# Token shift by DMA copies, one transpose for the x tile, and rearranged seams between the layers

**Trace summary.** The page is one execution under the profiler, slowest core; times in us unless marked ns, Lnnn a source line. Parts: engine busy times, 40 slices in busy tenths (PEclk is TensorE's granted clock), DMA queues, the critical chain, the costliest instruction groups (busy, mean ns, idle before and its releaser), DMA issues.

```text
span 3706.2 us, 119370 instructions
## 1 busy us (share of the span) xinstructions
PE 3417.7 (92%) x46324; PEld 2798.4 (76%) x46324; DVE 3076.3 (83%) x4952; ACT 2005.4 (54%) x3948; POOL 2753.6 (74%) x1889
## 2 busy tenths in 40 slices
PE   4776999998999998999998999998999998999998
PEld 3654788887788877788877788877788877788876
DVE  4887999985999985999985999985999985999985
ACT  2343566653566653566653566653566653566653
POOL 2333888883888883888883888883888883888882
PEclk8787999999999999999999999999999999999998
DMA  1001000001000001000001000001000001000000
GB/s 42 7 7 33 1 0 0 0 0 30 1 0 0 0 0 30 1 0 0 0 0 30 1 0 0 0 0 30 1 0 0 0 0 30 1 0 0 0 0 23
DMA packets 41696, 25.21 MB, mean 7 GB/s; under 512 B 18317, under 2 KB 40081, under 8 KB 40849
## 3 DMA queue, kind: packets, MB, share of 16 engines
q1 hardware_dynamic: 41616, 23.99, 2.3%
HBM read 21.88 MB, written 2.10 MB: 6 GB/s over the span
## 4 chain that ended last, share of the span: by engine, by line
PE 66%; DVE 13%; ACT 12%; issue 6%; POOL 1%; DVEq 1%; SPq 0%; DMA 0%; ACTq 0%; POOLq 0%
PE banks L574 48%; PE banks L706 10%; PE banks L695 7%; DVE t L1039 6%; ACT prob L486 6%; ACT sq L482 5%; PE banks L628 1%; DVE x_l L946 1%; DVE x_nm L933 1%; PE banks L819 1%; DVE xf L1055 0%; DVE x_v L923 0%; DVEq L1055 0%; PE banks L651 0%; DVE banks L1030 0%
## 5 line engine op out<-in xcount | busy, mean ns | idle before, releaser
L364 POOL TENSOR_TENSOR rinv<-rinv,neghalf 128x16 f32<-128x16 f32 x384 | 1123.5, 2926 | 31.9
L374 POOL TENSOR_TENSOR qk<-t,rinv 128x1024 f32<-128x1024 f32 x384 | 731.8, 1906 | 30.1
L478 ACT ACTIVATE sq<-banks 128x512 f32<-128x512 f32 x384 | 229.6, 598 | 923.9 <-PE banks L574 923.9
L574 PE MATMUL banks<-wqkv_hi,xs_hi 128*128 128x512 f32 (+1 forms) x1536 | 597.2, 389 | 29.7 <-DVE t L1039 15.4
L1024 DVE TENSOR_TENSOR t<-banks,tab 128x1024 f32<-128x1024 f32 x384 | 470.3, 1225 | 162.8 <-ACT sq L482 162.4
L356 POOL TENSOR_TENSOR sq<-sq 128x512 f32<-128x512 f32 x384 | 491.8, 1281 | 57.7 <-ACT sq L482 55.8
L574 PE MATMUL banks<-wqkv_hi,xs_lo 128*128 128x512 f32 (+1 forms) x1536 | 525.2, 342 | 0.0
L574 PE MATMUL banks<-wqkv_lo,xs_hi 128*128 128x512 f32 (+1 forms) x1536 | 524.8, 342 | 0.0
L1030 DVE TENSOR_TENSOR banks<-banks,tab 128x1024 f32<-128x1024 f32 x384 | 469.7, 1223 | 0.2
L1039 DVE TENSOR_TENSOR t<-banks,t 128x1024 f32<-128x1024 f32 x384 | 467.9, 1218 | 1.0
L706 PE MATMUL banks<-ident,qk 128*128 128x128 f32 x3072 | 437.8, 281 | 11.5 <-POOL qk L374 11.5
(11 more groups left out here) (125 smaller groups left out, 6605.0 us busy)
## 6 DMA issues: line engine op xcount, KB each, us to landing
wcur<-in_L_ffn_Wqkv_dram SPq DMA_DIRECT2D x6, 1536.0 KB, 6.4
wcur<-in_L_ffn_Wo_dram SPq DMA_DIRECT2D x6, 512.0 KB, 7.3
xr<-in_x_dram SPq DMA_DIRECT2D x4, 512.0 KB, 6.4
ctxs<-in_ctx_dram SPq DMA_DIRECT2D x32, 64.0 KB, 1.7
out_dram<-xr SPq DMA_DIRECT2D x8, 256.0 KB, 2.4
wcur<-in_L_ffn_W_dram SPq DMA_DIRECT2D x6, 341.0 KB
wcur<-in_L_ffn_W_dram SPq DMA_DIRECT2D x6, 128.0 KB
wcur<-in_L_ffn_b_dram SPq DMA_DIRECT2D x30, 0.5 KB
```

Source lines behind the costliest of these rows:

```text
L364: pool.tensor_tensor(rinv[:, k, :, :], rinv[:, k, :, :], neghalf[:, :].rearrange("p (a b) -> p a b", a=2), ALU.pow).then_inc(S("a_rinv"), 1)
L374: pool.tensor_tensor(qk[:, k, :, :, :], t1[:, k, :, :, :], rinv[:, k, :, :].unsqueeze(3).to_broadcast([P, 2, HH, DH]), ALU.mult).then_inc( ...
L478: act.activation(sq[:, k, 0, :, :], src[:, 0, :].rearrange("p (h d) -> p h d", d=DH), ACT.Square).then_inc(S("a_sq_q"), 1)
L574: return pe.matmul(dst, a, b, start=start, stop=stop, skip_group_check=True)
```

**Timings so far.**

| what | value |
|---|---|
| time, median of 3 runs | 3717.18 us (3715.82 to 3720.64) |
| the profiled execution: its time / its span | 3708.03 us / 3706.2 us |
| busy: TensorE, VectorE, GpSimd, ScalarE | 3417.7, 3076.3, 2753.6, 2005.4 us |
| chain of waits: TensorE, VectorE, ScalarE | 66%, 13%, 12% |
| four transposes of 128 x 128 in a row (L779) | 0.60 us |
| one feed-forward group, in the chain of waits (7.98 + 0.44) | 8.42 us |
| VectorE from the first statistics of a group (876.40) to the end of its normalisation (879.41 + 1.37) | 4.38 us |
| first Gelu table load in the last attention steps, in the chain | 1.28 us |
| a store of 256 KB, issue to landing | 2.4 us |
| from VectorE's sum `t` to the projection that needs its bank, a step with an x transposition (778.91 + 1.22 to 780.65) | 0.52 us |

**Reference program.**

```python
def shift_tokens(t):                      # half of the channels come from the token before
    a, s = jnp.split(t, 2, -1)
    s = jnp.pad(s, ((0, 0), (1, 0), (0, 0)))[:, :-1]
    return jnp.concatenate([a, s], -1)

x = x + tanh(g_xattn) * cross_attention(layernorm(x), ctx, ctx)     # 64 sequences of 64 tokens, 128 channels
h = layernorm(x)
for i in range(6):
    h = attn_layer(shift_tokens(h), Wqkv[i], q_scale[i], k_scale[i], Wo[i]) + h     # 16 heads of 64, local window
    h = ffn_layer(shift_tokens(h), ln_g[i], ln_b[i], W1[i], b1[i], W2[i], b2[i]) + h
return x + tanh(g_ffn) * h

# ffn_layer: layer norm over the shifted tokens, @ W1 + b1, a * gelu(gate), @ W2 + b2
# attn_layer: q and k normalised per head, times a table of rotary factors and q_scale or k_scale
```

**Patch.**

- `xc` (a shifted tile) and the new `fxs` (a shifted group) are written by DMA from `xf`: one transfer for the half that stays and one for each of two sequences for the half that moves. One buffer each; the copy of a tile waits for the transposition of the tile before (`a_xT`), that of a group for the normalisation of the group before (`f_xn`).
- The x tile is transposed by two transposes (128 and 64 columns) in place of two matmuls of 192 columns with shift matrices. ScalarE's copy to `xc` and TensorE's `shifted` are gone; VectorE reads `fxs` in place of PSUM.
- The rotary table is built in two pieces by VectorE in the last feed-forward group, from `scales` of its own; x tile 0 of the next layer is transposed, evacuated and split in that group too.
- In the last four attention steps the first group's statistics, normalisation and first two parts of `hidden` are listed one step earlier than before or moved in; the Gelu table is loaded one step later.
- The DMA queue's order is written out for a layer, weights included.

The diff, cut to its core:

```diff
                         load_mlp(wcur[0:hn, c + j:c + j + 1],
                                  b1[one, HID * n + h0:HID * n + h0 + hn].rearrange("l (p one) -> (l p) one", one=1))
                 load_mlp(wcur[HID - 256:HID - 255, C_W2 + 2 * DM:C_LN], b2[one, :])
+
+            def token_shifted(dst, src, loaded):
+
+                straight, moved = slice(0, DM // 2), slice(DM // 2, DM)
+                sp.dma_start(dst(slice(0, P), straight), src(slice(0, P), straight)).then_inc(loaded, 16)
+                for b in range(2):
+                    sp.dma_start(dst(slice(SEQ * b + 1, SEQ * b + SEQ), moved),
+                                 src(slice(SEQ * b, SEQ * b + SEQ - 1), moved)).then_inc(loaded, 16)
+
+            def shifted_tile(l, t):
+
+                hold(sp, S("a_xT"), l * TILES + t)
+                token_shifted(lambda p, d: xc[p, d],
+                              lambda p, d: xf[p, bass.ds(t + 1, 1), d].rearrange("p one d -> p (one d)"), xc_loaded)
+
+            def shifted_group(l, g):
+
+                hold(sp, S("f_xn"), l * GROUPS + g)
+                token_shifted(lambda p, d: fxs[p, :, d],
+                              lambda p, d: xf[p, bass.ds(GT * g + 1, GT), d], fxs_loaded)
+
+            def layer(l, last=False):
+
+                hold(sp, S("f_res"), l * GROUPS)
+                shifted_tile(l, 2)
+                hold(sp, S("f_y"), l * GROUPS)
+                load_mlp_weights(l)
+                with sp.Fori(3, TILES) as t:
+                    shifted_tile(l, t)
+                hold(sp, S("a_res"), l * OUTS + 2 * GT + 1)
+                shifted_group(l, 0)
+                if not last:
+                    hold(sp, S("a_y"), (l + 1) * OUTS)
+                    load_attn(l + 1)
+                hold(sp, S("tab_crossed"), l + 1)
+                hold(sp, S("tab_direct"), l + 1)
+                load_scales(l if last else l + 1)
+                hold(sp, S("a_res"), (l + 1) * OUTS)
+                with sp.Fori(1, GROUPS) as g:
+                    shifted_group(l, g)
+                hold(sp, S("f_res"), l * GROUPS + 1)
+                shifted_tile(l + 1, 0)
+                if not last:
+                    shifted_tile(l + 1, 1)
+
+            load_attn(0)
+            load_scales(0)
+            hold(sp, S("shifted_cleared"), 2)
+            hold(sp, S("x_out"), TILES)
+            shifted_tile(0, 0)
+            shifted_tile(0, 1)
+            with sp.Fori(0, DEPTH - 1) as l:
+                layer(l)
+            layer(DEPTH - 1, last=True)
             with sp.Fori(0, GROUPS) as g:
                 hold(sp, S("final_ready"), g + 1)
                 sp.dma_start(out_d[:, bass.ts(g, GT), :], xr[:, bass.ts(g, GT), :]).then_inc(stored, 16)
...
                     squares_q(l, s + 4, k % 2)
                 if within(i, k, 4):
                     squares_k(l, s + 4, k % 2)
+                if k in waiting:
...
                         act.activation(part, FX, ACT.Identity, scale=wcur[:, C_LN:C_LN + 1],
                                        bias=wcur[:, C_LN + 1:C_LN + 2]).then_inc(S(done), 1)
 
-                def first_group(k):
-                    if k == 2:
-                        act.wait_ge(wm_loaded, (l + 1) * 16 * MLP_DMAS)
-
...
-                with act.Fori(0, GROUPS - 1) as g:
+                def first_norm():
+                    act.wait_ge(wm_loaded, (l + 1) * 16 * MLP_DMAS)
+                    evac_xn(0)
+
+                def first_gelu():
+                    act.activation(gelu_first[:, :], ones[:, 0:1], ACT.Gelu)
+                    gelus(0, (0,))
+
+                run_steps(act, l, step, {2: first_norm, 3: first_gelu})
+                gelus(0, (1, 2))
+                evac_xn(1)
+                with act.Fori(1, GROUPS - 1) as g:
                     gelus(g)
                     evac_xn(g + 1)
                 gelus(GROUPS - 1)
+                evac_x(l + 1, 0, 0)
 
 
         @block.tensor
@@ -667,11 +716,11 @@
 
...
 
             def transpose_x(l, t):
-                pe.wait_ge(S("a_xc"), l * COPIES + t + 1)
-                mm(TB[0:64, 0, 0:XW], xc[:, 0:64], identw[:, :])
-                mm(TB[64:128, 0, 0:XW], xc[:, 64:128], shiftw[:, :]).then_inc(S("a_xT"), 1)
-
-            def project(l, t, par, half, dst):
+                pe.wait_ge(xc_loaded, (l * TILES + t + 1) * 16 * PARTS)
+                pe.transpose(TB[:, 0, 0:P], xc[:, :], ident[:, :])
+                pe.transpose(TB[:, 0, P:XW], xc[0:SEQ, :], ident[0:SEQ, 0:SEQ]).then_inc(S("a_xT"), 1)
...
 
 
                 pe.wait_ge(S("a_xhi"), l * TILES + t + 1)
@@ -681,6 +730,8 @@
                     return a[:, c:c + HH * DH]
 
                 for n, done in enumerate(("a_q", "a_k")):
+                    if n == 1 and res is not None:
+                        pe.wait_ge(S("f_res"), res)
...
-            def heads_out(n, half):
+            def heads_out(n, half, dst=Y):
 
                 pe.wait_ge(S("a_oT"), n)
                 for r in range(PAIRS):
                     c = C_WO + DM * (PAIRS * half + r)
-                    m = mm(Y, oT[:, r, :], wcur[:, c:c + DM], start=r == 0, stop=r == PAIRS - 1)
+                    m = mm(dst, oT[:, r, :], wcur[:, c:c + DM], start=r == 0, stop=r == PAIRS - 1)
                 m.then_inc(S("a_y"), 1)
 
-            def step(l, i, k):
+            def step(l, i, k, waiting):
                 s, n = 4 * i + k, l * UNITS + 4 * i + k + 1
 
                 transpose_p(n)
                 if within(i, k, 1):
                     transpose_qk(n + 1, (k + 1) % 2, n + 1)
-                heads_out(n - 1, (k + 1) % 2)
+                heads_out(n - 1, (k + 1) % 2, Y if within(i, k, 1) else YL)
                 if k % 2 == 0 and within(i, k, 4):
                     pe.wait_ge(S("a_qT"), n + 1)
                     transpose_x(l, 2 * i + k // 2 + 2)
+                if k in waiting:
+                    waiting[k][0]()
 
                 pe.wait_ge(S("a_probT"), n)
                 hold(pe, S("a_oT"), n - 1)
@@ -781,14 +834,15 @@
                 m.then_inc(S("a_otr"), 1)
                 if within(i, k, 2):
                     values(l, n + 1, (k + 2) // 2 % 2, k % 2)
-
+                elif waiting[k][1] is not None:
+                    waiting[k][1]()
+
+            transpose_x(0, 0)
             with pe.Fori(0, DEPTH) as l:
                 pe.wait_ge(wa_loaded, (l + 1) * 16 * ATTN_DMAS)
...
-                    mm(dst[:, :, 64:DM], shift[:, :], xg[:, :, 64:DM], start=False).then_inc(S("f_xs"), 1)
-
                 def transposed(g):
                     pe.wait_ge(S("f_xn"), l * GROUPS + g + 1)
+                    pe.wait_ge(S("f_xT"), l * GROUPS + g)
                     for t in range(GT):
                         m = pe.transpose(FX[:, P * t:P * t + P], fxn[:, t, :], ident[:, :])
                     m.then_inc(S("f_tr"), 1)
...
                             dst = banks[0:hn, 2 + 2 * j + a, :]
@@ -837,46 +886,45 @@
 
                     pe.wait_ge(S("f_res"), l * GROUPS + g)
                     for j, (_, hn) in enumerate(HJ):
-                        if j == 2 and meanwhile is not None:
+                        pe.wait_ge(S("f_h"), (l * GROUPS + g) * 3 + j + 1)
+                        if j == 1 and meanwhile is not None:
                             meanwhile()
-                        pe.wait_ge(S("f_h"), (l * GROUPS + g) * 3 + j + 1)
                         rows = hn + 1 if j == 2 else hn
                         for t in range(GT):
                             m = mm(FY[:, P * t:P * t + P], fhT[0:rows, j, P * t:P * t + P],
                                    wcur[0:rows, C_W2 + DM * j:C_W2 + DM * (j + 1)], start=j == 0 and t == 0, stop=j == 2)
                     m.then_inc(S("f_y"), 1)
 
-                def first_group(k):
-
-                    if k == 1:
-
-                        pe.wait_ge(S("a_sum"), (l + 1) * UNITS)
-                        shifted(0)
-                    if k == 2:
-                        transposed(0)
-
-                run_steps(pe, l, step, first_group)
-                heads_out((l + 1) * UNITS, 1)
-                hold(pe, wm_loaded, (l + 1) * 16 * MLP_DMAS)
-                hold(pe, S("w1_split"), l + 1)
-
+                def first_norm():
+
+                    pe.wait_ge(S("a_sum"), (l + 1) * UNITS)
+                    transposed(0)
+
+                def first_hidden():
+
+                    hold(pe, wm_loaded, (l + 1) * 16 * MLP_DMAS)
+                    hold(pe, S("w1_split"), l + 1)
+                    hidden(0, (0,))
+
+                def second_hidden():
+
+                    hold(pe, S("a_sub"), (l + 1) * UNITS)
+                    hidden(0, (1,))
+
+                run_steps(pe, l, step, {2: (first_norm, first_hidden), 3: (second_hidden, None)})
+                heads_out((l + 1) * UNITS, 1, YL)
+
+                hold(pe, S("a_oT"), (l + 1) * UNITS)
+                hidden(0, (2,))
+                transposed(1)
                 hold(pe, S("a_res"), (l + 1) * OUTS)
-
```

(132 more changed lines are left out.)

12 lines of the change are left out of this document (2 added, 10 removed).

**After the run.** Change in run time: +0.39%.

The changed kernel took 3727.93 us (median of 8 runs, 3726.74 to 3730.47) against 3712.13 us for the kernel before in the same comparison: ratio 1.0039, 95% interval 1.0029 to 1.005. It is slower by 0.4%.

A forecast was written before the change was run, and what follows sets the result against it. TensorE was taken to pace the kernel where the change acts, for most of an attention step and nearly all of a feed-forward group. 45 + 18 + 12 + 24 - 35 - 2 = 62 us saved gave 3655 us, range 3605 to 3700.

The forecast's parts named there:

- a copy that waits in the queue behind 2 MB of weights: Feed-forward group 1: its copy lands 11 us after the last output product, second group some 7 us late, five layers: 35 us lost.
- four gains: Forecast savings: attention transposes 45 us, feed-forward groups 18, end of a layer 12, last attention steps 24.
- The step that failed most: Last attention steps: normalisation and Gelu table load leave the chain, about 4 us a layer, 24 us in all.
- a loop of 7.9 us: Feed-forward groups: copy, statistics, GpSimd and normalisation take 7.9 us against 8.4; 0.5 saved for six groups and layers, 18 us.
- The x tile: Attention: two transposes take about 0.23 us where 0.48 passed before; 0.25 us saved, 30 tiles x 6 layers, 45 us.
- The layer's end: End of a layer: x tile 0 is ready in time; 3.0 us go, less 0.6 for a table piece, 2.4 x 5, 12 us.
- The first tile's copy: First tile: its DMA costs 2 us.
- the five terms: The parts of the forecast's sum, written there as 45 + 18 + 12 + 24 - 35 - 2 = 62 us.
- The strongest way to slower: Feed-forward groups: small DMA pieces exceed 5.5 us, loop 9.9 us, 54 us lost, attention transposes save little: 3735 us; slower 0.06.

**Why the prediction was wrong.**

**The outcome and its main cause.** A gain of 62 us was forecast, and the kernel became 0.4% slower (3727.93 against 3712.13 us). The largest loss is the DMA queue's order: the shifted copy of feed-forward group 1 is issued behind the next layer's attention weights and the six small loads of the scales, and VectorE stands 11.4 us for it after the last residual in five layers, but 4.7 us in the last, where nothing is loaded at that point. From the exponential of the last attention step to group 1 this costs 36 us in the five layers. With the copy of group 1 moved ahead of these loads alone the kernel took 3678.74 us, 49 us less and 0.95% under the kernel before. With that, a buffer for each group, the copies of groups 2 to 6 ahead of the loads as well and GpSimd's order changed it took 3637.06 us.

**This loss was foreseen, 35 us, as a copy that waits in the queue behind 2 MB of weights.** The size is right. Where the time goes was not said: of the 6.7 us between the two waits, 5.6 pass before the copy is issued, while the queue issues the eight loads (the six of the scales, 16 to 32 KB each, take 4.4 us), and the landing is some 1 us longer. The Trainium skill, "DMA: Bandwidth & Descriptors", section "Queues, rings and completion order", says that each DMA engine consumes its ring of a queue in order; the trace agrees, as the last small load lands at 855.72 us and the copy after it, by 856.5. What failed are four gains that were to pay for this loss.

**The step that failed most: that the last attention steps would lose the normalisation and the Gelu table load from the chain, 24 us in all.** From the exponential of the 61st to that of the 64th and last step they became 17 us longer. The step assumed that listing the normalisation one step earlier takes it off the chain. But three engines take part. GpSimd, whose order was not changed, came to the statistics 8.6 us after they were ready (820.6 to 829.2), behind the last unit's norms and the split of W1; VectorE waited 5.0 us for it with the attention's own work behind the wait; and TensorE's transposes of that group, which waited 2.95 us for VectorE, now stand ahead of the last product of probabilities and values and the last scores. After this stop the granted clock was 0.65 to 0.69 until the last exponential in five of six layers, which is about 6 of the 17 us. The Gelu load did leave the path, and from the last exponential to the last residual it is 8.3 us instead of 9.3; that is small beside it. With the deviation computed ahead of the split alone, these steps gave back 9.4 of the 17 us, but the kernel took 3725.94 us, within 2 us of the changed one. So the order's effect is shown in these steps, and a gain in the whole time is not.

**The feed-forward groups: 18 us forecast from a loop of 7.9 us, 2 us measured at 8.45 us.** The step named the right loop (copy, statistics, GpSimd, normalisation, with one buffer) and mis-sized the copy. It was estimated at 3.5 us from a store of 256 KB that lands in 2.4 us. It takes 4.1 us: 1.8 us in which the three transfers are issued, and 2.3 us until the data are there. The 0.6 us more are the whole gain, so TensorE's 0.96 us of matmuls were exchanged for a wait of nearly the same length. With a buffer for each group and nothing else changed the period was 7.54 us, TensorE's own, and the kernel took 3712.12 us, 16 us under the changed one.

**The x tile: 45 us forecast, 24 us measured.** The saving does lie on TensorE's path: from the exponential of the first step to that of the 61st each of six layers is 4.1 us shorter. The term that was mis-sized is the two transposes, put at 0.15 us for the one of 128 columns and half of that for the one of 64, from four in a row that take 0.60 us with the end of the last one counted. Both take 0.20 us from start to start, 0.40 together where 0.23 was forecast and the matmuls before took 0.48. That gives 0.08 us a tile, 14 us in 180 tiles; the rest of the 24 us lies ahead of the transposes, and its cause stays open.

**The layer's end: 12 us forecast, 5 us measured in the five layers.** The x tile was in time, as forecast. What the step left out is a stop of TensorE of 2.4 to 4.0 us at the top of the layer, from the end of its last matmuls, that the profile gives no reason for. The addition came 1.0 us late and not 0.6, behind a table piece of 2.37 us (the other took 2.27 us, for 1024 elements each, where before 2048 took 2.29 us with GpSimd starting 0.3 us after it; GpSimd's split of the attention weights runs beside both pieces). But it ends 0.8 us before the projection, so this cost nothing beside the stop. Whether the stop also lay hidden in the kernel before can't be told from these traces.

**The first tile's copy: 2 us lost forecast, 2.2 us gained measured.** The start of the kernel takes 383.0 to 385.5 us in kernels that don't differ there, so this says nothing, and the term of 2 us is not shown.

**The chances.** Faster was given 0.90 because the five terms were added as if independent. They are not: three of them meet in the same 40 us around the start of the feed-forward, where the orders of the DMA queue, VectorE, TensorE and ScalarE were rewritten and GpSimd's was not. The strongest way to slower that was named, a group loop of 9.9 us, is not what happened.

**What to carry to other kernels.**

A copy that replaces compute belongs ahead of the bulk loads in its queue, and its buffer should not be the one that the step before still reads: moving one copy was worth 49 us here and the buffers 16, where dropping the shift matmuls of the attention gave 24. Count the small loads too, since each one takes the queue's time to issue. Work that is listed earlier on one engine is not done earlier if an engine that feeds it keeps its old order, and everything listed behind it then waits as well: follow the item through all the queues before counting it as gone. Price a DMA in a loop by issue plus landing, per transfer, and not by bytes.

**What the runs showed of the hardware.**

- Issuing one transfer of the group's copy holds the DMA-issuing queue for 0.68 us (the half that stays) or 0.8 us (each of the other two); the three take 1.8 us from the first to the start of the transfer in the chain, against 2.3 us for the landing of 254 KB. Six loads of 16 or 32 KB behind the weights took 4.4 us to issue, the first of them 1.93 us and the others 0.33 to 0.40 us each.
- A transpose that writes 128 x 64 took as long on TensorE as the one of 128 x 128 before it, 0.20 us from start to start, where the starts of four transposes of 128 x 128 in a row (L779 before) are 0.11 us apart.
- VectorE's normalisation from SBUF took 1.12 us for four tiles alone and 2.83 us beside GpSimd's split; the two instructions that started just after one of GpSimd's lasted as long as that one, 0.76 and 1.64 us against 0.34.
- After TensorE had stood 2.95 us for the normalisation, the granted clock until exponential 64, the last of the layer, was 0.65 to 0.69 in five layers and 1.00 in one, 4.9 to 5.2 us against 3.8; with the deviation first it had stood 2.15 us, and the clock was 1.00 in four layers and 0.63 and 0.65 in two.
